# Turning the feed forward's operands: by VectorE in blocks through device memory in place of TensorE

### What is the reference?

```python
def _L0_ffn_ref(x, c1_w, c2_w, w1, w2t):          # 2048 tokens, DIM 512, INTER 1792, SPARSITY 32, RANK 16
    inter = xf @ c1_w.T @ c2_w.T                  # low rank selector
    blk = inter.reshape(B * T, n_blocks, SPARSITY)
    idx = jnp.argmax(blk, axis=-1) + jnp.arange(0, INTER, SPARSITY)
    h = relu(einsum('bkm,bm->bk', w1[idx], xf))   # one inner value of each block of 32
    out = einsum('bk,bkm->bm', h, w2t[idx])
...
x = x + tanh(g_xattn[0]) * attention(layernorm(x), ...)
x = x + tanh(g_ffn[0]) * _L0_ffn_ref(layernorm(x), ...)
```

### Which lines change?

In the feed forward x and the picked values are no longer turned by TensorE. VectorE turns blocks of 32 x 32 (`transpose`), the result is stored to device memory and loaded back so that whole blocks change places; ScalarE takes the high part and GpSimd the low part, now from SBUF. The weights' rows are laid out on the host in the order of the blocks. x is prepared for six tiles in attention (four before), ScalarE copies the selector one tile earlier, the hidden products run two tiles ahead of the output, the banks of PSUM are given out anew, and three pieces of w2 are loaded by ScalarE's queue.

```diff
-X2R = 5
+X2R = 9
+X_EARLY = 6
+HALF = [(0, 1024), (1024, 768)]
...
 # sync (DMA issue)
+            def store_xf(t):
+                sp.wait_ge(dve_xb, t + 1)
+                sp.dma_start(xf_d[t], fxb[t % 2][:, :]).then_inc(xf_out[t % 2], 16)
+
+            def load_xf(t):
+                sp.wait_ge(xf_out[t % 2], 16 * (t // 2 + 1))
+                if t >= 2:
+                    sp.wait_ge(pool_fx, t - 1)
...
+                sp.dma_start(xfr[t % 2][:, :, :], xf_d[t].rearrange("(q g) (r f) -> (g r) q f", q=4, r=4))\
+                    .then_inc(xf_in[t % 2], 16)
+
+            def store_h(t, i):
+                sp.wait_ge(dve_hb, 2 * t + i + 1)
+                sp.dma_start(h_d[i][t], hmb[i][:, :]).then_inc(h_out[i], 16)
+
+            def load_h(t, i):
+                sp.wait_ge(h_out[i], 16 * (t + 1))
+                if t:
+                    sp.wait_ge(pool_hl, 4 * (t - 1) + 2 * i + 2)
+                sp.dma_start(hraw[i][:, :, :], h_d[i][t].rearrange("(q g) (r f) -> (g r) q f", q=4, r=4))\
+                    .then_inc(h_in[i], 16)
...
+            for j in range(-1, PAIRS + 1):
+                ahead = 0 <= j and j + 6 < PAIRS
+                if j + 1 < PAIRS:
+                    store_h(j + 1, 1)
+                if ahead:
+                    store_xf(j + 6)
+                if X2R <= j + 7 < PAIRS:
+                    load_x2(j + 7)
+                if j + 1 < PAIRS:
+                    load_h(j + 1, 0)
+                if ahead:
+                    load_xf(j + 6)
+                if j + 1 < PAIRS:
+                    load_h(j + 1, 1)
+                if j > 0:
+                    sp.wait_ge(dve_o, j)
+                    sp.dma_start(out[j - 1], x2[(j - 1) % X2R][:, :]).then_inc(out_sem[(j - 1) % X2R], 16)
+                if j + 2 < PAIRS:
+                    store_h(j + 2, 0)
...
 # GpSimd
+            def fx_lo(t):
+                pool.wait_ge(act_fx, t + 1)
+                pool.tensor_tensor(xft_part(t, 1), by_chunk(xfr[t % 2], 0, CH), xft_part(t, 0).bitcast(F32), ALU.subtract)\
+                    .then_inc(pool_fx, 1)
+
+            def ht_lo(t, g):
+                pool.wait_ge(act_h, 4 * t + g + 1)
+                pool.tensor_tensor(hmt_part(g, 1), hraw_part(g), hmt_part(g, 0).bitcast(F32), ALU.subtract)\
+                    .then_inc(pool_hl, 1)
...
             for j in range(PAIRS):
...
+                if j > 0:
+                    for g in range(4):
+                        ht_lo(j, g)
+                if j + 7 < PAIRS:
+                    do_rstd(LN + j + 7)
+                if j % 2 == 0 and j + 5 < PAIRS:
+                    fx_lo(j + 5)
+                if j + 3 < PAIRS:
+                    rank(j + 3)
...
 # scalar
-            def ht_hi(t, k):
-                a, w = TGRP[k]
-                act.wait_ge(pe_ht, 4 * t + k + 1)
+            def ht_hi(t, g):
+                act.wait_ge(h_in[g // 2], 16 * (t + 1))
                 if t:
-                    act.wait_ge(pe_ou, 4 * (t - 1) + k + 1)
-                act.activation(hmt[0][:, a:a + w, :].rearrange("p a b -> p (a b)"),
-                               bank[f_bank[("ht", t, k)]][:, 0:w * P], ACT.Copy).then_inc(act_h, 1)
+                    act.wait_ge(pe_ou, 4 * (t - 1) + g + 1)
+                act.activation(hmt_part(g, 0), hraw_part(g), ACT.Copy).then_inc(act_h, 1)
...
 # vector
             def f_norm(ts_):
...
+                    ln_norm(LN + t, fxn[:, :], x2[t % X2R][:, :])
+                    dve.wait_ge(dve_xn, LN + t + 1)
                     if t >= 2:
+                        dve.wait_ge(xf_out[t % 2], 16 * (t // 2))
+                    dve.transpose(fxb[t % 2][:, :], fxn[:, :]).then_inc(dve_xb, 1)
...
-            def ht_lo(t, k):
...
+            def turn_h(t, i):
+                a, w = HALF[i]
+                dve.wait_ge(dve_hm, 4 * t + 2 * i + 2)
+                if t:
+                    dve.wait_ge(h_out[i], 16 * t)
...
+                dve.transpose(hmb[i][:, :], hm[:, a:a + w]).then_inc(dve_hb, 1)
...
 # tensor
-            def f_transpose_x(t):
-                pe.wait_ge(*bank_free(("x", t)))
-                pe.wait_ge(dve_xn, LN + t + 1)
-                for c in range(CH):
-                    mm = pe.transpose(bank[f_bank[("x", t)]][:, c * P:(c + 1) * P],
-                                      fxn[t % 2][:, c * P:(c + 1) * P], ident[:, :])
-                mm.then_inc(pe_x, 1)
...
-            def transpose_h(t, k):
-                a, w = TGRP[k]
-                pe.wait_ge(*bank_free(("ht", t, k)))
-                pe.wait_ge(dve_hm, 4 * t + k + 1)
-                for c in range(a, a + w):
-                    mm = pe.transpose(bank[f_bank[("ht", t, k)]][:, (c - a) * P:(c - a + 1) * P],
-                                      hm[:, c * P:(c + 1) * P], ident[:, :])
-                mm.then_inc(pe_ht, 1)
...
-            for j in range(1, PAIRS):
-                prep = j % 2 == 0 and j + 3 < PAIRS
+            for j in range(1, PAIRS + 1):
                 for k in range(4):
                     output(j - 1, k)
-                    transpose_h(j, k)
-                    if prep and k == 1:
-                        f_transpose_x(j + 2)
-                        f_transpose_x(j + 3)
...
                 for k in range(4):
-                    if j + 1 < PAIRS:
-                        hidden(j + 1, k)
                     if j + 2 < PAIRS:
-                        selector(j + 2, k)
+                        hidden(j + 2, k)
+                    if j + 3 < PAIRS:
+                        selector(j + 3, k)
...
 # host
-    c1 = np.broadcast_to(a["L0_ffn_c1_w"].T[:, None, :], (D, P // RANK, RANK)).reshape(D, P)
+    c1 = np.broadcast_to(by_block(a["L0_ffn_c1_w"].T)[:, None, :], (D, P // RANK, RANK)).reshape(D, P)
-    w1 = a["L0_ffn_w1"].T.reshape(CH, P, INTER).transpose(1, 0, 2)
+    w1 = by_block(a["L0_ffn_w1"].T).reshape(CH, P, INTER).transpose(1, 0, 2)
```

More of the change, by code:

```diff
@@ L133, in ffn_uses @@
 def ffn_uses():
[L135 to L148, removed]
-        for k in range(4):
[L150 to L157, removed]
-            if j + 1 < PAIRS:
-                out.append((("h", j + 1, k), k % 2))
+    used = {}
@@ new lines, in next_of @@
+    def next_of(banks, use):
+        k = used.get(banks, 0)
+        used[banks] = k + 1
+        return (use, banks[k % len(banks)])
+    sel, hid = (2, 3), (4, 5, 1, 6, 0)
+    out = [(("t", 0), 0), (("sel", 0, 0), 7), (("sel", 0, 1), 0)]
+    out += [next_of(sel, ("sel", 0, k)) for k in (2, 3)]
+    out += [next_of(sel, ("sel", 1, k)) for k in (0, 1)]
+    out += [next_of(hid, ("h", 0, k)) for k in (0, 1)]
+    out += [next_of(sel, ("sel", 1, k)) for k in (2, 3)]
+    out += [next_of(hid, ("h", 0, k)) for k in (2, 3)]
@@ new lines, in ffn_uses @@
+    out.append(next_of(sel, ("t", 1)))
+    out += [next_of(hid, ("h", 1, 0)), (("h", 1, 1), 7), next_of(sel, ("sel", 2, 0))]
+    for k in (2, 3):
+        out += [next_of(hid, ("h", 1, k)), next_of(sel, ("sel", 2, k - 1))]
+    out += [next_of(hid, ("h", 2, 0)), next_of(sel, ("sel", 2, 3))]
+    out.append(next_of(hid, ("h", 2, 1)))
+    for k in (2, 3):
+        out += [next_of(hid, ("h", 2, k)), next_of(sel, ("sel", 3, k - 2))]
+    for j in range(1, PAIRS + 1):
+        out.append(next_of(hid, ("out", j - 1)) if j == PAIRS - 1 else (("out", j - 1), 7))
+        if j == 1:
+            out += [next_of(sel, ("sel", 3, k)) for k in (2, 3)]
+        if j % 2 and j + 3 < PAIRS:
+            out.append(next_of(sel, ("t", (j + 3) // 2)))
+        for k in range(4):
@@ L160, in ffn_uses @@
             if j + 2 < PAIRS:
-                out.append((("sel", j + 2, k), 2 + k % 2))
-    out.append((("out", PAIRS - 1), 7))
-    return [(use, (0, 7, 2, 3, 4, 5, 6, 1)[b]) for use, b in out]
+                out.append(next_of(hid, ("h", j + 2, k)))
+            if j + 3 < PAIRS:
+                out.append(next_of(sel, ("sel", j + 3, k)))
+    return out
 def build(nc, x, ctx_t, bias, mask, gates, wq, wk, wv, wo, c1, c2, w1, w2, out):
@@ L182, in build @@
     x1_d = nc.dram_tensor("x1", [PAIRS, P, D], F32, kind="Internal").ap()
+    xf_d = nc.dram_tensor("ffn_xn_by_block", [PAIRS, P, D], F32, kind="Internal").ap()
+    h_d = [nc.dram_tensor(f"h_by_block{i}", [PAIRS, P, w], F32, kind="Internal").ap() for i, (_, w) in enumerate(HALF)]
     kept_d = nc.dram_tensor("w_hi_lo", [KEPT, 2, P, PIECE], F32, kind="Internal").ap()
@@ L279, in build @@
                                       (132, 105)))]
-        x2 = [at(f"x1_tile{i}", [P, D], F32, kb) for i, kb in enumerate((136, 138, 140, 112.5, 157))]
-        fxn = [at(f"xn{i}", [P, D], F32, kb) for i, kb in enumerate((204, 142))]
+        x2 = [at(f"x1_tile{i}", [P, D], F32, kb) for i, kb in enumerate((206, 208, 210, 212, 214, 216, 146, 174, 0.5))]
+        fxn = at("xn", [P, D], F32, 204)
+        fxb = [at(f"xn_by_block{i}", [P, D], F32, 218 + 2 * i) for i in range(2)]
+        xfr = [at(f"raw_xft{i}", [P, 4, P], F32, 140 + 2 * i) for i in range(2)]
```

(209 more changed lines are left out.)

69 lines of the change are left out of this document (28 added, 41 removed).

### Where does the old version spend its time?

How to read it: one execution, slowest core, us unless ns; L and a number is a source line. 1 busy time by engine, 2 the same in 40 slices (tenths; PEclk the granted TensorE clock), 3 DMA queues, 4 the chain that set the end, 5 groups by cost and what they waited for, 6 DMA issues and landing times.

```text
span 1836.2 us, 35147 instructions
## 1 busy us (share of the span) xinstructions
PE 1814.1 (99%) x13884; PEld 1505.0 (82%) x13884; DVE 1145.9 (62%) x1798; ACT 683.2 (37%) x1761; POOL 844.1 (46%) x734
## 2 busy tenths in 40 slices
PE   9999999999999999999999999999999999999999
PEld 7788878788888878888878888888888888888887
DVE  6566567544556673334357667786766887777773
ACT  5232324322322342333346556555565522222221
POOL 7734537755234887778734334333343121111110
PEclk9999999999999999999999999999999999999999
DMA  5555556444544645467658878799787650000000
GB/s 221 192 175 178 198 199 234 151 181 174 183 149 161 207 154 173 166 225 243 224 216 351 344 277 320 297 377 350 279 325 294 246 209 24 27 26 24 24 12 18
DMA packets 114900, 359.34 MB, mean 196 GB/s; under 512 B 12080, under 2 KB 20656, under 8 KB 104240
## 3 DMA queue, kind: packets, MB, share of 16 engines
q1 hardware_dynamic: 114736, 357.09, 52.8%
HBM read 229.11 MB, written 127.93 MB: 194 GB/s over the span
## 4 chain that ended last, share of the span: by engine, by line
PE 60%; DVE 2%; issue 1%; ACT 1%; DMA 0%; DVEq 0%; ACTq 0%
PE bank L1539 16%; PE bank L1541 16%; PE bank L1540 16%; PE bank L1644 3%; PE bank L1608 3%; PE bank L1624 2%; PE bank L1758 1%; PE bank L1735 1%; DMA x_tile<-in_x 0%; ACT scores L944 0%; PE bank L1713 0%; PE bank L1724 0%; DVE attn_sum L1347 0%; DVE attn_t_lo L1319 0%; DVE attn_sum L1340 0%
## 5 line engine op out<-in xcount | busy, mean ns | idle before, releaser
L1539 PE MATMUL bank<-tokens_hi,wkq_hi 128*128 128x512 f32 x888 | 346.7, 390 | 7.4 <-issue 4.1
L1541 PE MATMUL bank<-tokens_hi,wkq_lo 128*128 128x512 f32 x888 | 345.6, 389 | 0.0
L1540 PE MATMUL bank<-tokens_lo,wkq_hi 128*128 128x512 f32 x888 | 345.5, 389 | 0.0
L802 POOL TENSOR_TENSOR wkq_lo<-raw_wkq,wkq_hi 128x768 fp32r<-128x768 f32 x126 | 276.7, 2218 | 128.3 <-ACT wkq_hi L908 128.3
L1539 PE MATMUL bank<-wo_hi,attn_t_hi 128*128 128x512 f32 x512 | 205.7, 402 | 1.2 <-DVE attn_t_lo L1319 1.2
L1539 PEld LDWEIGHTS bank<-tokens_hi,wkq_hi 128*128 128x128 f32 x888 | 166.7, 188 | 45.7 <-issue 6.8
L1541 PE MATMUL bank<-wo_hi,attn_t_lo 128*128 128x512 f32 x512 | 199.8, 390 | 0.0
L1540 PE MATMUL bank<-wo_lo,attn_t_hi 128*128 128x512 f32 x512 | 199.3, 389 | 0.0
L1541 PEld LDWEIGHTS bank<-tokens_hi,wkq_lo 128*128 128x128 f32 x888 | 166.7, 188 | 34.8
L1540 PEld LDWEIGHTS bank<-tokens_lo,wkq_hi 128*128 128x128 f32 x888 | 166.7, 188 | 34.2
L944 ACT ACTIVATE scores<-scores,negmax 128x64 f32<-128x64 f32 x512 | 172.1, 337 | 44.8 <-DVE negmax L1226 44.8
(11 more groups left out here) (137 smaller groups left out, 3676.4 us busy)
## 6 DMA issues: line engine op xcount, KB each, us to landing
k_t<-c SPq DMA_DIRECT2D x128, 256.0 KB, 2.0
v_by_token<-c SPq DMA_DIRECT2D x128, 256.0 KB, 2.0
q_t<-c SPq DMA_DIRECT2D x128, 256.0 KB, 2.4
kt<-k_t SPq DMA_DIRECT2D x16, 2048.0 KB, 9.0
qt<-q_t SPq DMA_DIRECT2D x16, 2048.0 KB, 13.8
v<-v_by_token SPq DMA_DIRECT2D x16, 2048.0 KB, 12.4
raw_wkq<-in_wk SPq DMA_DIRECT2D x32, 512.0 KB, 4.3
raw_wv<-in_wv SPq DMA_DIRECT2D x16, 1024.0 KB, 8.5
```

Of the source, the lines that this page charges most:

```text
L802: pool.tensor_tensor(lo, job_raw(r)[:, a:b, :].rearrange("p a (c w) -> p a c w", c=2), hi.bitcast(F32), ALU.subtract)\
L1539: pe.matmul(o, a[0], b[0], start=first_mm, stop=False, skip_group_check=not grouped)
L1540: pe.matmul(o, a[0], b[1], start=False, stop=False, skip_group_check=not grouped)
L1541: return pe.matmul(o, a[1], b[0], start=False, stop=last_mm, skip_group_check=not grouped)
```

### How fast was the old version?

| | before |
|---|---|
| time, median of 3 runs | 1838.78 us (1838.73 to 1839.73) |
| profiled execution: its time; its span | 1837.98 us; 1836.2 us |
| TensorE busy; weight load busy | 1814.1 us (99%); 1505.0 us (82%) |
| VectorE; ScalarE; GpSimd busy | 1145.9 us (62%); 683.2 us (37%); 844.1 us (46%) |
| DMA moved | 359.34 MB, mean 196 GB/s |

### Did it help?

New time over old: 0.9927, so faster.

| | before | after |
|---|---|---|
| time, median | 1838.76 us (1838.21 to 1839.73) | 1825.26 us (1825.07 to 1826.26) |
| profiled execution: its time; its span | 1837.98 us; 1836.2 us | 1826.26 us; 1824.5 us |
| TensorE busy | 1814.1 us (99%) | 1784.3 us (98%) |
| VectorE; ScalarE; GpSimd busy | 1145.9; 683.2; 844.1 us | 1152.9; 685.4; 963.9 us |
| DMA moved | 359.34 MB | 397.06 MB |

The ratio is 0.9927, with a 95% interval of 0.991 to 0.9944: 13.5 us faster, where 30 were forecast. The profiled executions, from which all rows come, lie 11.7 us apart.

What follows compares the result with a forecast made beforehand. The prediction took TensorE to bound the kernel through the feed forward. From 1838.8 us it took 31 us for the removed turns and added 1.5 us for the handover, giving 1809 us, range 1804 to 1821.

Steps and rivals of the forecast that it cites:

- That TensorE bounds the feed forward and that four turns cost it 0.43 us, 31 us in all: Feed forward: TensorE busy 40.00 of 40.00 us; removing 72 times four turns at 0.43 us saves 31 us.
- That VectorE and GpSimd have room for the turns and the low parts: Feed forward tiles: VectorE turns 3.2 us, gives up 2.5 and x's low parts; GpSimd roughly 6 us in about 20.
- That the trip through device memory is hidden by two tiles of lead: Feed forward: hidden products run two tiles, about 20 us, ahead of the output, expected to hide the long trip.
- I take off 1 to 2 us for longer chains where attention hands over: Handover from attention to feed forward: longer chains reduce the gain by 1 to 2 us, entered in the sum as 1.5.
- The strongest way to the other side: Feed forward: unhidden picking-to-parts chain, TensorE waits over 2 us in each of 16 tiles, near 1845 us; slower 0.04.

Runs made afterwards that it cites:

- with two: Changed kernel with x's tile 5 first on GpSimd and VectorE's low-rank copy of tiles 4 and 5 moved ahead of the first maxima of tile 2: 1823.3 us.
- with four: Changed kernel with x's tile 5, the low-rank copy, picked tile 1's low parts and tile 0's last output step moved ahead of the picking chain: 1822.1 us.

### Why was the prediction wrong?

**The kernel became 13.5 us faster because TensorE no longer turns 288 blocks, worth about 31 us; it did not become 31 us faster because some 20 us of that, in the profiled execution, came back as waiting and slow clock near the start of the feed forward, where TensorE is tied to the late chain of VectorE and GpSimd that picks the largest inner values.** (The profiled executions lie 11.7 us apart, the medians 13.5.) In that picking chain VectorE marks the maxima of a tile, GpSimd ranks them (the earlier is larger), and VectorE finds the first, picks and turns; then comes the mark of the next tile.

- *That TensorE bounds the feed forward and that four turns cost it 0.43 us, 31 us in all: right.* With the picked values turned twice in the kernel before, the time rose by 22.0 us for 224 more turns, 0.39 us for four, which would be 28 us for all 288. In the traces the feed forward, from its first hidden product to the last step of its last tile, took 12.2 us less (345.9 for 358.1); with the 20.1 us of wait and slow clock that it holds after the change (14.75 + 1.42 + 0.65 + 0.56 of waits, 2.7 of clock) and the 0.7 us that it held before, TensorE's own work became 31.6 us shorter.
- *That VectorE and GpSimd have room for the turns and the low parts: right as an average.* In the body of the feed forward VectorE is busy for 32 us of 40, GpSimd for 23, and TensorE for 40.
- *That the trip through device memory is hidden by two tiles of lead: right in the body, where TensorE does not wait once, and wrong at the start.* The lead has to be built there, and the trip was at its longest: beside the loads of w2 the first store was issued 3.6 us after its blocks were turned, and the first two landed in 9.3 to 10.6 us; with five of the seven pieces of w2 left out they landed in 2.4 to 3.4 us. This was worth 3.7 us alone and 4.7 to 5.9 us beside other edits. The Trainium skill ("DMA: Bandwidth & Descriptors", Issuing engines are not separate DMA queues) says that transfers issued by ScalarE and SyncE run on the same engines and interleave; the trace agrees, since SyncE's first store, issued at 1493.7 us, took 9.3 us while ScalarE's last piece of w2, issued at 1495.5 to 1495.8 us, was on its way. No run here has all pieces on SyncE, so whether the second queue helped is not shown.
- *"I take off 1 to 2 us for longer chains where attention hands over": this is the step that failed. The term measured 20 us.* No row stood behind the 1 to 2 us. What came is the late start of a chain: GpSimd's rank of tile 2 began 13 us later than before, by 3 us that were there at tile 1, 6 us of turns and of waiting for a store between the rank of tile 1 and the mark of tile 2, and 4 us behind low parts on GpSimd. TensorE at the same time asks sooner: the low-rank product of tiles 4 and 5, whose x stood in line behind that rank, now lies before the output of tile 1 in its order and no longer behind it, and TensorE was there at 1515.8 us, where it began it at 1532.3 before the change. The 1 to 2 us allowed for neither. How the 20 us divide between the late chain and the earlier demand stays open, since no run put TensorE's order back.
- *The likeliest simple reason, one instruction out of place, is also wrong.* The 14.8 us of wait fell at x's tile 5, ready but in line behind the chain on GpSimd. With that place moved the kernel took 1827.4 us, with two 1823.3, with four 1822.1: the wait went on to the next thing that the chain releases. With the four places moved and the chain of four tiles made shorter by leaving out most of GpSimd's rank, it took 1813.3. Four places gave 3.2 us, the shorter chain 8.8 us more.
- *The strongest way to the other side*, over 2 us of wait in each of 16 tiles, did not come: the waits are at the first tiles and then none. (Its 1845 us would need 2.3 us in each; 2 us give 1840.)

### What carries over to other kernels?

A pipeline with a deeper lead has to be filled: price the start, tile by tile, by when the slowest chain delivers the first tiles, and not only the body by busy shares. A chain that runs nearly as slowly as its consumer (here about 18 us for a tile against 20.4) makes up only about 2 us of a late start with each tile, so what delays its first link, a store beside a bulk load or other work put ahead of it on the same engine, is paid almost in full. A new order of the consumer can move the time at which it asks as well: here by 16 us. When a wait names an engine's instruction whose inputs were long ready, look at what stands before it on that engine, and before moving it ask whether the next consumer waits for the same chain.

### What did the runs show of the hardware?

- An instruction of VectorE grew longer where GpSimd works at the same time. VectorE's search for the first of the marked maxima over 128 x 1792 took 2.02 us on the mean before and 2.44 after, the same instruction. After the change it took 2.03 us where GpSimd stood still and 2.75 where GpSimd was in the low parts of picked values all the while (VectorE's timeline):

```profile
1520.39 2.03 DVE L1517 TENSOR_TENSOR first_max<-is_max,block_first 128x1792 bf16<-128x1792 bf16 x1
...
1539.10 2.75 DVE L1517 TENSOR_TENSOR first_max<-is_max,block_first 128x1792 bf16<-128x1792 bf16 x1
```

  GpSimd's four low parts of a tile took 6.26 us there; in the last tile, with VectorE all but idle, they took 1.29 + 1.29 + 1.98 = 4.6. The Trainium skill ("GPSIMD Engine Reference", Key points) says that the two engines share their interfaces to SBUF. The traces agree, by these numbers.
- An issue of a transfer on SyncE took 6.05 us, where its neighbours of the same line took 0.63, at 1487.6 us with loads of w2 on their way; the store of picked values stood behind it from 1490.1 to 1493.7. In all five kernels with the new order of work and all loads one such issue took 4.7 to 6.8 us; in the four with five of the seven pieces of w2 left out none took over 0.51. What holds the issue was not tried.
